# Splitting the scan's weights on GpSimd during the channel attention instead of during the two convolution networks

## The chip, the cores and the metric

The kernel runs on all 8 cores of one Trainium2 chip; each core holds one image of the batch of 8 and runs the same program. The metric is the device time, in microseconds, of the slowest core.

## The reference, cut to what matters

Four layers in a row, each added to its own input, each fed with a group norm of x (16 groups of 3 channels), on x of 8 x 48 x 64 x 64:

```
x = x + L0(_gn(x))   # channel attention: 1x1 conv, depthwise 3x3 -> q, k, v (48 channels, 8 heads of 6);
                     # q, k divided by their length over the 4096 pixels;
                     # softmax(q k^T * 6**-0.5) over 6 x 6 per head, times v, 1x1 conv
x = x + L1(_gn(x))   # 1x1 conv to 288, depthwise 3x3 -> q, k, v of 96; 8x8 patches:
                     # irfft2(rfft2(q) * rfft2(k)); layer norm over channels, gamma, beta; v * that; 1x1 conv
x = x + L2(_gn(x))   # as L1 with its own weights
x = x + L3(_gn(x))   # scan: row n+1 = row + conv1d(row n, 48x48x5): down, up, right, left
```

The scan's three sets of weights (down, right, left) are 48 x 48 x 5 each. The length of q, a sum of q*q over all pixels, is what GpSimd's squares below are for.

## The kernel before, in words

**Phases.** Setup and group norm, channel attention (to about 66 us of the profiled run), the first network L1 (to about 158 us), the second, L2 (to about 247 us), and the scan (to the end). An image is cut into 8 slabs (`SLABS`) of 8 rows, each of 4 blocks (`BLOCKS`) of 128 pixels.

**The attention, per block b = 0 to 31.** TensorE runs the 7 passes of a 3x3 convolution (L820) into one of 4 PSUM banks. ScalarE copies half of it (`fold_in`, L1206), VectorE adds the halves into `qk0` and `v_pix` (`fold`, L1592 and L1593) and counts `att_evac`. TensorE may start a block when the block four before it has been folded (L815). TensorE also sums the products q k^T (L780). For each pair j of blocks GpSimd squares q (`square_pair`, L601) and adds it to `q_total` (L604); the last two blocks are squared one by one (`square_last`, L610). Between pairs, GpSimd issues loads: `gated` says after which pair, j = 1, 4, 7 and 10. The fold of block b waits until the pair that used its place in `qk0`, a ring of 8 blocks, has been squared.

**The attention's end.** TensorE's program goes on in this order: the last products, a transpose of v, a small product for the length of k (L837), then a wait for all of GpSimd's squares, then the length of q:

```
pe.wait_ge(q_added, SUMMED_PAIRS - 1)
pe.wait_ge(q_squared, SUMMED_PAIRS + 2)
```

(L838 and L839), 4 small products (L842), x into PSUM (`keep_x`, L846, needed in any case), the product of the softmax with the projection (L853) and the mix (L857). The softmax runs on VectorE and ScalarE beside `keep_x`.

**The scan's weights.** The scan multiplies in three bf16 parts. Part 0 is ScalarE's cast of `w_scan` (L1217), made after block 28 (`SCAN_CAST_AT`). Parts 1 and 2 are made by GpSimd, in 12 pieces of 112 x 384: for each of three ways, a subtraction (L633), a cast (L635), a subtraction (L637) and a cast (L639). In both networks one piece follows GpSimd's three multiplications and additions of a slab (`gain`, L652 to L656), in the slabs o = 1 to 6. TensorE first needs the parts at the scan (`pe.wait_ge(scan_w, 3)`).

**A slab of a network.** TensorE's order in a slab: two of four blocks of the convolution (9 passes L897, 2 passes L905), the projection (L941), the spectra (L915), `inverse` (L923) of the slab before, `turn` (L933). VectorE multiplies the spectra (L1644 to L1650); L1650, the last of these, writes `joined`, for which `inverse` waits.

Of the kernel before, what the change touches and what calls it, by code (L numbers as in the profile page):

```python
# [26 lines left out]
SLABS = H // SLAB_ROWS  # L27
PAIRS = SLABS // 2
BLOCKS = SLAB // 128
STAGED = SLAB_ROWS + 2  # L30
SLOTS = 3
# [13 lines left out]
SPAN = HALF + C  # L45
# [12 lines left out]
PASSES, TAPS, ATT_PASSES = 11, 9, 7  # L58
# [5 lines left out]
def build(nc, d):  # L64
    ctx = ExitStack()
    with ctx:
# [34 lines left out]
        gains = put("gains", 4, CQ)  # L101
# [16 lines left out]
        w_scan = put("w_scan", 9, 128)  # L118
# [34 lines left out]
        whole_dft = place("whole_dft", 128)  # L153
# [17 lines left out]
        def sem(name):  # L171
            return ctx.enter_context(nc.semaphore(name))
# [4 lines left out]
        rows_var, rows_std_ready = sem("rows_var"), sem("rows_std_ready")  # L177
        w_scale_ready, rows_scale_ready, w_shift_ready, bias_done, ones_scaled = sem("w_scale_ready"), sem("rows_scale_ready"), sem("w_shift_ready"), sem("bias_done"), sem("ones_scaled")
        tap_table_loaded, pw0_loaded, taps_spread, taps_copied, staged_act = sem("tap_table_loaded"), sem("pw0_loaded"), sem("taps_spread"), sem("taps_copied"), sem("staged_act")
        first_loaded, att_loaded, loaded = sem("first_loaded"), sem("att_loaded"), sem("loaded")  # L180
        raw_loaded = [None, sem("raw1_loaded"), sem("raw2_loaded")]
        x_in = [sem(f"x_in{e}") for e in range(PAIRS)]
        cleared, dve_step, pool_step = sem("cleared"), sem("dve_step"), sem("pool_step")
# [7 lines left out]
        parts, t_ready, c_ready = sem("parts"), [sem(f"t_ready{k}") for k in range(SLOTS)], [sem(f"c_ready{k}") for k in range(SLOTS)]  # L191
# [106 lines left out]
        def moved(phase, o):  # L298

            slabs = [(n // SLABS, n % SLABS) for n in range(phase * SLABS + o + 1)]  # L300
            before = [moves(*at) for at in slabs if slot_of(*at) == slot_of(phase, o)]
            return 16 * sum(t for t, c in before), 16 * sum(c for t, c in before)
# [31 lines left out]
        MIX_ORDER = (0, 1, PAIRS - 1, 2)  # L334
        PRODUCT_PIECES = 4
        PRODUCTS_AT = (3, 7, 15, 23)
        SCAN_CAST_AT = 28
        LATER_PRODUCTS_AT = (1, 2, 4, 5)
        CENTRE_TAPS = [slice(1, 2), slice(4, 8, 3)]
        LEFT_TAPS, RIGHT_TAPS = slice(0, 7, 3), slice(2, 9, 3)  # L340
# [11 lines left out]
        SPLIT = 5  # L352

        def taps_load(l, rows):
            return raws[l][:, rows, :], d[f"taps{l}"][rows, :].partition_broadcast(128)

        def small_load(l):
            return raws[l][:, TAPS:, :], d[f"raw_small{l}"]

        RAW_LOADS = 3  # L360
        SUMMED_PAIRS = SLABS * BLOCKS // 2 - 1

        FIRST_LOADS = [(first_consts[:, :], d["first_consts"])]
        TABLE_PIECES = [slice(0, 3), slice(3, 6), slice(6, ATT_PASSES)]
        ATT_LOADS = [(small48[0:C, :], d["small48"]), (eye_and_inverse[:, :, :], d["eye_and_inverse"])]
        LOADS = [
            (w_scan[0:SPAN], d["w_scan"]), (whole_dft[:, :], d["whole_dft"]), (gains[:, :, :], d["gains"].partition_broadcast(128)),
            (w_outT_both[0:CQ, :, :], d["w_outT"]), (b_out_both[:, :], d["b_out"]), (weight_groups[:, :, :], d["weight_groups"])]

        OUT_PARTS = 8  # L370
# [199 lines left out]
        def _(pool):  # L570
# [12 lines left out]
            def raw_load(l, load):  # L583
                pool.dma_start(*load).then_inc(raw_loaded[l], 16)
# [21 lines left out]
            def square_last(b):  # L606

                pool.wait_ge(att_evac, b + 1)
                q = qk0[:, b % QK_RING, 0:C]
                pool.tensor_tensor(q_square[:, (SUMMED_PAIRS) % 2, b % 2, :], q, q, ALU.mult).then_inc(q_squared, 1)  # L610

            gated = {1: ATT_LOADS, 4: LOADS[0:1], 7: LOADS[1:2], 10: LOADS[2:]}
            for j in range(SUMMED_PAIRS):
                square_pair(j)
                for dst, src in gated.get(j, []):
                    pool.dma_start(dst, src).then_inc(att_loaded if j == 1 else loaded, 16)
                if j == SUMMED_PAIRS - 2:
                    pool.wait_ge(t_ready[(SLABS - 1) % SLOTS], moved(0, SLABS - 1)[0])
                    raw_load(2, small_load(2))
            for b in range(2 * SUMMED_PAIRS, SLABS * BLOCKS):  # L620
                square_last(b)
            pool.wait_ge(c_ready[(SLABS - 1) % SLOTS], moved(0, SLABS - 1)[1])
            raw_load(2, taps_load(2, slice(0, SPLIT)))
            raw_load(2, taps_load(2, slice(SPLIT, TAPS)))

            def split_scan_weights(n):

                step, way = n % 4, slice(3 * (n // 4), 3 * (n // 4) + 3)
                whole, rest, first, second = w_scan[0:SPAN, way, :], w_rest[0:SPAN, way, :], w_part[0][0:SPAN, way, :], w_part[1][0:SPAN, way, :]
                if n == 0:  # L630
                    pool.wait_ge(scan_first, 2)
                if step == 0:
                    then_wait(pool.tensor_tensor(rest, whole, first, ALU.subtract))  # L633
                elif step == 1:
                    then_wait(pool.tensor_copy(second, rest))  # L635
                elif step == 2:
                    then_wait(pool.tensor_tensor(whole, rest, second, ALU.subtract))  # L637
                else:
                    pool.tensor_copy(w_part[2][0:SPAN, way, :], whole).then_inc(scan_w, 1)  # L639

            SCAN_PIECES = 12

            def gain(l, i):
                m, o, blk = i + l * SECOND_HALF, slab_of(i), blocks_of(i)
# [36 lines left out]
            for l in range(2):  # L681
                pool.wait_ge(lo_bottom, l + 1)
                wait_slot(pool, l + 1, 1)
                move_centre(pool, l + 1, 1)
                move_middle(pool, l + 1, 1)
                if l == 0:
                    for t in (rows_in, cols_in):
                        pool.dma_start(t[C:HALF, :, :], d["ones_rows"]).then_inc(ones_in, 16)
                pool.wait_ge(staged, (l + 1) * SLABS + 2)
                pool.wait_ge(right_ready, l + 2)  # L690
                move_sides(pool, l + 1, 1)
                for o in range(SLABS + 1):
                    run(gain, l, o - 2)
                    if 0 < o <= SCAN_PIECES // 2:
                        split_scan_weights(SCAN_PIECES // 2 * l + o - 1)
                    if o == SLABS - 1:
                        gains_ahead(l)
                gain(l, FIRST_HALF)
                if l == 0:
                    then_wait(pool.memset(turn_part[:, :, :, :], 0.0))  # L700
                    for pw in range(2):
                        src = slice(HALF * pw, HALF * pw + C)
                        for parity in range(2):
                            pool.tensor_copy(turn_part[src, pw, parity, HALF * parity:HALF * parity + C], eye[src, src]).then_inc(turn_built, 1)
                            pool.wait_ge(turn_built, 2 * pw + parity + 1)
# [375 lines left out]
        def _(act):  # L1081
# [119 lines left out]
            for o in range(SLABS):  # L1201
                for k in range(BLOCKS):
                    b = BLOCKS * o + k
                    act.wait_ge(att_conv, b + 1)
                    wait(act, att_evac, b - 1)
                    act.copy(fold_in[:, b % 2, :], ps_att[b % QKV_BANKS][:, 3 * C:6 * C]).then_inc(att_half, 1)  # L1206
                    if k == 0 and o % 2 and o // 2 + 2 < PAIRS:
                        normalise_x(o // 2 + 2)
                    if b in (5, 9, 13):
                        act.copy(taps_c[ONES:128, b // 4 - 1], ones_row[ONES:128, :].unsqueeze(1).broadcast_to([128 - ONES, STAGED, W]))  # L1210
                    if k == 2 and o + 2 < SLABS:
                        shift_middle(o + 2)
                    if b == SCAN_CAST_AT:
                        act.wait_ge(att_loaded, 16 * len(ATT_LOADS))
                        act.wait_ge(loaded, 16 * len(LOADS))
                        act.copy(one_part[:, :], eye).then_inc(scan_first, 1)
                        act.copy(w_part[0][0:SPAN], w_scan[0:SPAN]).then_inc(scan_first, 1)  # L1217
                    if k == 0 and o >= 3 and o % 2:
                        save_v((o - 3) // 2)
# [113 lines left out]
            for h, par, rows in ((0, 0, FIRST_ROWS), (0, 0, OTHER_ROWS), (0, 1, OTHER_ROWS), (1, 0, ALL_ROWS), (1, 1, ALL_ROWS)):  # L1333
                src, dst = spread_of(h, par, rows)
# [694 lines left out]
```

## Time and profile before

| | |
|---|---|
| median of 3 runs | 395.58 us (395.06 to 398.26) |
| the profiled execution | 394.95 us |
| its slowest core's span (core 2) | 393.1 us; the eight cores 389.4 to 393.1 us |
| around the span | 1.85 us |
| busy share PE, VectorE, ScalarE, GpSimd | 92%, 72%, 47%, 46% |
| mean granted clock of TensorE, by core | 0.957 to 0.972 |

Times inside the profile are microseconds from the start of core 2's first instruction. The profile comes from one execution, which is 0.63 us shorter than the median of the runs. Engines are named PE (TensorE), DVE (VectorE), ACT (ScalarE), POOL (GpSimd) and SP (SyncE). A clock of 1.0 is 2.4 GHz, one of 0.5 is 1.2 GHz.

### The profile page before, as it was taken

The page shows a single profiled execution, that of the slowest core. Times are in us where ns is not written, and L with a number is a line of the kernel's source. Part 1 is how long each engine was busy: PE and PEld are TensorE (multiplying, and loading weights), DVE is VectorE, ACT ScalarE, POOL GpSimd, SP SyncE. Part 2 cuts the span into 40 slices and gives each one's busy share as a digit, 9 for nine tenths or more (in the row PEclk, how much of TensorE's full clock was granted, in tenths as well). Part 3 has the DMA queues.
Part 4 walks back from the last instruction along what each step waited for, and adds up shares of the span by engine and source line. Part 5 has one row for each costly group of instructions (what it writes and reads, how often), then busy time and mean ns, then how long its engine had stood idle before and what let it go on. Part 6 is the DMA issues. An engine that isn't in the chain of part 4 may idle for free.

```text
span 393.1 us, 13515 instructions; the slowest of 8 cores (389.4 to 393.1 us)
## 1 busy us (share of the span) xinstructions
PE 362.7 (92%) x5087; PEld 324.0 (82%) x5087; DVE 283.2 (72%) x1274; ACT 185.1 (47%) x522; POOL 181.7 (46%) x414
## 2 busy tenths in 40 slices
PE   3589999897999998997999996999999999999996
PEld 3579995786888874896888882899999989999995
DVE  5865736867877887737776768577777787777775
ACT  3767457744666665454655565582134461111110
POOL 7235740404333364213433365255555545556774
PEclk9999999998999995599999999689999999999999
DMA  5767544452232310144232100000000000000101
GB/s 144 205 156 166 125 93 149 95 110 59 59 57 59 58 17 2 41 92 82 59 57 60 16 0 3 4 3 4 4 5 4 3 4 5 3 4 9 31 24 33
DMA packets 15188, 20.69 MB, mean 53 GB/s; under 512 B 8441, under 2 KB 9497, under 8 KB 15090
## 3 DMA queue, kind: packets, MB, share of 16 engines
q1 hardware_dynamic: 13200, 14.69, 17.3%
q0 software_dynamic: 1552, 4.77, 5.3%
q8 instruction: 40, 0.66, 0.7%
q10 hardware_dynamic: 370, 0.35, 0.4%
q14 instruction: 26, 0.21, 0.2%
HBM read 6.94 MB, written 0.79 MB: 20 GB/s over the span
## 4 chain that ended last, share of the span: by engine, by line
PE 35%; POOL 19%; DVE 17%; issue 17%; DMA 6%; ACT 4%; SPq 1%; POOLq 1%; DVEq 0%; ACTq 0%
POOL below L725 18%; PE bank L897 8%; PE bank L820 7%; PE bank L915 4%; PE bank L923 3%; DVE joined L1650 3%; DMA taps<-xh 2%; PE bank L905 2%; DMA x_rows<-in_x 2%; DVE other L1645 2%; PE bank L933 2%; PE bank L941 2%; PE bank L780 2%; DVE joined L1648 2%; DMA taps_c<-taps 1%
## 5 line engine op out<-in xcount | busy, mean ns | idle before, releaser
L988 PE MATMUL bank<-fronts,w_part 112*128 112x32 bf16 x2274 | 117.0, 181 | 1.7 <-DVE fronts L1823 0.7
L725 POOL TENSOR_TENSOR below<-fronts 112x64 f32<-112x64 f32 (+1 forms) x256 | 74.9, 293 | 63.1 <-DVE fronts L1823 56.2
L988 PEld LDWEIGHTS bank<-fronts,w_part 112*128 112x128 bf16 x2274 | 91.5, 97 | 4.7 <-DVE fronts L1823 1.4
L897 PE MATMUL bank<-w_conv,taps 128*128 128x288 f32 x504 | 81.9, 308 | 0.0
L1010 PE MATMUL bank<-fronts,w_part 112*128 112x64 bf16 (+1 forms) x1155 | 80.1, 196 | 0.0
L1823 DVE TENSOR_TENSOR fronts<-bank,below 112x32 f32<-112x32 f32 x508 | 76.7, 188 | 2.1 <-PE bank L988 0.6
L897 PEld LDWEIGHTS bank<-w_conv,taps 128*128 128x128 f32 x504 | 71.2, 190 | 4.4 <-ACT v_ring L1251 0.4
L1010 PEld LDWEIGHTS bank<-fronts,w_part 112*128 112x128 bf16 x1155 | 57.9, 98 | 0.0
L652 POOL TENSOR_TENSOR z<-z,gains 128x384 f32<-128x384 f32 x12 | 12.4, 1034 | 76.2 <-ACT z L1270 76.2
L1250 ACT COPY qk_now<-bank 128x192 f32<-128x192 f32 x64 | 21.1, 331 | 28.9 <-PE bank L905 25.9
L1044 PE MATMUL bank<-fronts,one_part 112*128 112x128 bf16 (+3 forms) x196 | 33.4, 227 | 0.3 <-DVE fronts L1823 0.3
L820 PE MATMUL bank<-w_att,taps 128*128 128x288 f32 x196 | 27.6, 297 | 0.0
L820 PEld LDWEIGHTS bank<-w_att,taps 128*128 128x128 f32 x196 | 26.1, 188 | 0.0
L915 PE MATMUL bank<-qk_now,whole_dft 128*128 128x384 f32 (+1 forms) x72 | 23.8, 452 | 0.1
L1360 ACT COPY cols_in<-bank 48x64 f32<-48x64 f32 (+1 forms) x68 | 15.8, 233 | 17.1 <-PE bank L1044 15.8
L905 PE MATMUL bank<-w_conv,taps_c 128*128 128x288 f32 x112 | 23.4, 296 | 0.4 <-DMA taps_c<-taps 0.4
L1270 ACT ACTIVATE z<-bank,ln_shift,ln_rstd 128x96 f32<-128x96 f32 x60 | 21.3, 443 | 0.9 <-DVE ln_shift L1669 0.9
L923 PE MATMUL bank<-joined,eye_and_inverse 128*128 128x384 f32 (+1 forms) x36 | 15.6, 518 | 6.2 <-DVE joined L1650 5.7
L1705 DVE SCALAR_TENSOR_TENSOR x_rows<-bank,b_out,x_rows 64x512 f32<-64x512 f32 (+1 forms) x18 | 12.3, 685 | 11.4 <-PE bank L941 8.7
L1655 DVE BATCH_NORM_STATS2 bank<-bank 128x6 f32<-128x96 f32 x64 | 12.4, 259 | 9.3 <-PE bank L923 9.3
L1815 DVE TENSOR_TENSOR fronts<-bank,rows_in 112x32 f32<-112x32 f32 x63 | 12.1, 192 | 9.5 <-PE bank L988 2.9
L905 PEld LDWEIGHTS bank<-w_conv,taps_c 128*128 128x128 f32 x112 | 17.7, 188 | 0.6 <-DMA taps_c<-taps 0.6
(233 smaller groups left out, 642.6 us busy)
## 6 DMA issues: line engine op xcount, KB each, us to landing
taps<-xm SPq DMA_DIRECT2D x20, 160.0 KB, 2.4
taps<-xh SPq DMA_DIRECT2D x35, 80.0 KB, 2.2
taps<-xm SPq DMA_DIRECT2D x21, 63.0 KB, 2.2
taps_c<-taps SPq DMA_DIRECT2D x14, 80.0 KB, 2.5
taps_c<-taps SPq DMA_DIRECT2D x14, 72.0 KB, 2.6
raw<-in_raw_small SPq DMA_DIRECT2D x1, 720.0 KB, 7.0
raw<-in_taps SPq DMA_DIRECT2D x1, 720.0 KB, 9.0
raw<-in_raw_small POOLq DMA_DIRECT2D x1, 720.0 KB, 4.5
```

The source lines that it names most:

```text
L725: pool.tensor_tensor(below[0:SPAN, s % BELOWS, at:, :], fronts[0:SPAN, s % FRONTS, at:2, 1:1 + U], upper(s, at, 2 - at)[:, :, 1:1 + U], AL ...
L820: mm = pe.matmul(ps_att[b % QKV_BANKS][:, 0:6 * C], att_pixels(p, o % SLOTS, k), flat(w_att[:, p]), start=(p == 0), stop=(p == ATT_PASSES ...
L897: pe.matmul(ps_qkv[b % 2][:, 0:3 * CQ], pass_pixels(p, slot_of(l + 1, o), b), w_conv[:, p, :], start=(p == 0), stop=False)
L905: mm = pe.matmul(ps_qkv[b % 2][:, 0:3 * CQ], pass_pixels(p, slot_of(l + 1, o), b), w_conv[:, p, :], start=False, stop=(p == PASSES - 1))
L915: pe.matmul(spectrum_out(i, n), whole_dft[:, :], qk_now[:, o % 2, blk, c0:c0 + CQ], start=True, stop=True).then_inc(f_done, 1)
L923: pe.matmul(inverse_out(i)[:, span(i, CQ)], inverse_dft, joined[:, span(i, CQ)], start=True, stop=True).then_inc(inv_done, 1)
L988: mm = pe.matmul(out, w_part[part][0:SPAN, 3 * way + du, :], front[:, :, du:du + U], start=first and du == 0, stop=last and du == 2, skip_ ...
L1010: pe.matmul(rest_out(m, part, len(piece)), w_part[order][0:SPAN, 3 * way_to(m - LAG * part) + du, :], front[:, :, du:du + U], start=order ...
L1044: mm = pe.matmul(sum_bank(run_, i)[:, (s - at) * U:(s - at + here) * U].rearrange("p (n u) -> p n u", u=U), one_part[0:SPAN, :], upper(s, ...
L1250: act.copy(qk_now[:, o % 2, k, :], ps[:, 0:2 * CQ])
L1270: act.activation(z[:, slab_of(i) % 2, k, :], inverse_out(i)[:, k * CQ:(k + 1) * CQ], ACT.Identity, bias=ln_shift[:, k:k + 1], scale=ln_rst ...
L1823: dve.tensor_tensor(fronts[0:SPAN, m % FRONTS, part, 1:1 + U], ps[0:SPAN, at:at + U], below[0:SPAN, (m - LAG) % BELOWS, part - 1, :], ALU. ...
```

## The change

- GpSimd's 12 pieces leave the two networks. Two pieces follow each of the pairs j = 8 to 13 of the attention (blocks 16 to 27), behind that pair's square and sum and behind the loads that are issued there, and ahead of pair j + 1.
- The load of `w_scan` is issued after pair 3, not pair 4, and has a semaphore of its own, `scan_loaded`.
- ScalarE's casts (`one_part`, and part 0 of the weights) move from block 28 to block 14, behind `shift_middle(5)`, and wait for `scan_loaded` and no longer for all loads.

```
-        SCAN_CAST_AT = 28
+        SCAN_CAST_AT, SCAN_PIECES_FROM = 14, 8
...
+        SCAN_LOADS = [(w_scan[0:SPAN], d["w_scan"])]
         LOADS = [
-            (w_scan[0:SPAN], d["w_scan"]), (whole_dft[:, :], d["whole_dft"]), ...
+            (whole_dft[:, :], d["whole_dft"]), ...
...
-            gated = {1: ATT_LOADS, 4: LOADS[0:1], 7: LOADS[1:2], 10: LOADS[2:]}
+            gated = {1: ATT_LOADS, 3: SCAN_LOADS, 7: LOADS[0:1], 10: LOADS[1:]}
             for j in range(SUMMED_PAIRS):
                 square_pair(j)
                 for dst, src in gated.get(j, []):
-                    pool.dma_start(dst, src).then_inc(att_loaded if j == 1 else loaded, 16)
+                    pool.dma_start(dst, src).then_inc({1: att_loaded, 3: scan_loaded}.get(j, loaded), 16)
+                if j >= SCAN_PIECES_FROM and 2 * (j - SCAN_PIECES_FROM) < SCAN_PIECES:
+                    for n in range(2):
+                        split_scan_weights(2 * (j - SCAN_PIECES_FROM) + n)
                 if j == SUMMED_PAIRS - 2:
                     pool.wait_ge(t_ready[(SLABS - 1) % SLOTS], moved(0, SLABS - 1)[0])
                     raw_load(2, small_load(2))
...
                 for o in range(SLABS + 1):
                     run(gain, l, o - 2)
-                    if 0 < o <= SCAN_PIECES // 2:
-                        split_scan_weights(SCAN_PIECES // 2 * l + o - 1)
...
                     if b == SCAN_CAST_AT:
                         act.wait_ge(att_loaded, 16 * len(ATT_LOADS))
-                        act.wait_ge(loaded, 16 * len(LOADS))
+                        act.wait_ge(scan_loaded, 16 * len(SCAN_LOADS))
```

## Rows read from the trace of the kernel before

**Rows 1.** The page, parts 1 and 2: TensorE's busy time; its granted clock in 40 slices

```profile
PE 362.7 (92%) x5087; PEld 324.0 (82%) x5087; DVE 283.2 (72%) x1274; ACT 185.1 (47%) x522; POOL 181.7 (46%) x414
...
PEclk9999999998999995599999999689999999999999
```

**Rows 2.** Timeline of PE around the squares (start us, us, engine, line, operation, count)

```profile
57.45 0.34 PE L842 MATMUL bank<-ones,q_total 128*48 128x1 f32 x4
...
57.90 3.27 PE L846 MATMUL bank<-x_rows,eye_and_inverse 128*128 128x512 f32 x8
```

**Rows 3.** Timeline of POOL, 42 to 57 us (in brackets: idle us, releaser)

```profile
42.24 0.52 POOL L601 TENSOR_TENSOR q_square<-qk 128x96 f32<-128x96 f32 x1
...
45.13 0.35 POOL L601 TENSOR_TENSOR q_square<-qk 128x96 f32<-128x96 f32 x1 [0.84 <-DVE v_pix L1593]
...
49.63 0.34 POOL L601 TENSOR_TENSOR q_square<-qk 128x96 f32<-128x96 f32 x1 [0.57 <-DVE v_pix L1593]
50.05 0.39 POOL L604 TENSOR_TENSOR q_total<-q_total,q_square 128x96 f32<-128x96 f32 x1
51.48 0.35 POOL L601 TENSOR_TENSOR q_square<-qk 128x96 f32<-128x96 f32 x1 [1.03 <-DVE v_pix L1593]
...
55.62 0.34 POOL L601 TENSOR_TENSOR q_square<-qk 128x96 f32<-128x96 f32 x1 [2.80 <-DVE v_pix L1593]
...
56.38 0.49 POOL L610 TENSOR_TENSOR q_square<-qk 128x48 f32<-128x48 f32 x2
```

**Rows 4.** Groups of POOL by form: two of the four steps of a split

```profile
L633 POOL TENSOR_TENSOR w_rest<-w_scan,w_part 112x384 f32<-112x384 f32 x3 | 2.8, 930 | 0.0
...
L635 POOL CAST w_part<-w_rest 112x384 bf16<-112x384 f32 x3 | 1.8, 614 | 0.0
```

**Rows 5.** Timeline of ACT: two block copies near 38.7 us, and the cast

```profile
38.68 0.46 ACT L1206 COPY fold_in<-bank 128x144 f32<-128x144 f32 x2
...
53.32 1.15 ACT L1217 CAST w_part<-w_scan 112x1152 bf16<-112x1152 f32 x1
```

**Rows 6.** DMA view of 32 to 34 us (KB, us from issue to landing)

```profile
w_scan<-in_w_scan POOLq DMA_DIRECT2D x1, 504.0 KB, 5.9
```

**Rows 7.** Timeline of all engines, first network, a slab whose split is a subtraction

```profile
104.05 0.93 POOL L637 TENSOR_TENSOR w_scan<-w_rest,w_part 112x384 f32<-112x384 f32 x1
...
104.33 1.06 DVE L1650 TENSOR_TENSOR joined<-joined,other 128x384 f32<-128x384 f32 x1
...
104.89 0.43 PE L905 MATMUL bank<-w_conv,taps_c 128*128 128x288 f32 x2
...
105.45 0.91 PE L923 MATMUL bank<-joined,eye_and_inverse 128*128 128x384 f32 x2
```

**Rows 8.** The same a slab later, whose split is a cast

```profile
114.19 0.43 PE L905 MATMUL bank<-w_conv,taps_c 128*128 128x288 f32 x2
...
114.46 0.81 PE L923 MATMUL bank<-joined,eye_and_inverse 128*128 128x384 f32 x2
```

**Rows 9.** Timeline of all engines around the longest wait of PE

```profile
93.06 0.99 POOL L656 TENSOR_TENSOR z<-z,v_ring 128x384 f32<-128x384 f32 x1
93.35 1.12 DVE L1650 TENSOR_TENSOR joined<-joined,other 128x384 f32<-128x384 f32 x1
94.00 0.83 POOL L635 CAST w_part<-w_rest 112x384 bf16<-112x384 f32 x1
...
94.52 1.01 PE L923 MATMUL bank<-joined,eye_and_inverse 128*128 128x384 f32 x1 [1.98 <-DVE joined L1650]
```

**Rows 10.** Windows view, 93 to 99 us, of cores 0 and 2

```profile
core 0: us, PE busy (x) PEld busy (x) DVE busy (x) ACT busy (x) POOL busy (x), PEclk, DMA share, GB/s
93.00:99.00 6.00, 5.78 (x35) 4.82 (x36) 4.65 (x16) 3.11 (x11) 1.52 (x2) 1.00 0.24 55
...
core 2: us, PE busy (x) PEld busy (x) DVE busy (x) ACT busy (x) POOL busy (x), PEclk, DMA share, GB/s
93.00:99.00 6.00, 4.48 (x19) 3.71 (x20) 3.89 (x15) 0.83 (x4) 1.77 (x2) 0.72 0.03 6
```

More of the change, by code:

```diff
@@ L179, in build @@
         tap_table_loaded, pw0_loaded, taps_spread, taps_copied, staged_act = sem("tap_table_loaded"), sem("pw0_loaded"), sem("taps_spread"), sem("taps_copied"), sem("staged_act")
-        first_loaded, att_loaded, loaded = sem("first_loaded"), sem("att_loaded"), sem("loaded")
+        first_loaded, att_loaded, scan_loaded, loaded = sem("first_loaded"), sem("att_loaded"), sem("scan_loaded"), sem("loaded")
         raw_loaded = [None, sem("raw1_loaded"), sem("raw2_loaded")]
@@ L365, in build @@
         ATT_LOADS = [(small48[0:C, :], d["small48"]), (eye_and_inverse[:, :, :], d["eye_and_inverse"])]
+        SCAN_LOADS = [(w_scan[0:SPAN], d["w_scan"])]
         LOADS = [
-            (w_scan[0:SPAN], d["w_scan"]), (whole_dft[:, :], d["whole_dft"]), (gains[:, :, :], d["gains"].partition_broadcast(128)),
+            (whole_dft[:, :], d["whole_dft"]), (gains[:, :, :], d["gains"].partition_broadcast(128)),
             (w_outT_both[0:CQ, :, :], d["w_outT"]), (b_out_both[:, :], d["b_out"]), (weight_groups[:, :, :], d["weight_groups"])]
@@ L610, in square_last @@
                 pool.tensor_tensor(q_square[:, (SUMMED_PAIRS) % 2, b % 2, :], q, q, ALU.mult).then_inc(q_squared, 1)
-            gated = {1: ATT_LOADS, 4: LOADS[0:1], 7: LOADS[1:2], 10: LOADS[2:]}
-            for j in range(SUMMED_PAIRS):
-                square_pair(j)
-                for dst, src in gated.get(j, []):
-                    pool.dma_start(dst, src).then_inc(att_loaded if j == 1 else loaded, 16)
[L617 to L624, printed above, removed]
             def split_scan_weights(n):
@@ L641, in _ @@
             SCAN_PIECES = 12
+            gated = {1: ATT_LOADS, 3: SCAN_LOADS, 7: LOADS[0:1], 10: LOADS[1:]}
+            for j in range(SUMMED_PAIRS):
+                square_pair(j)
+                for dst, src in gated.get(j, []):
+                    pool.dma_start(dst, src).then_inc({1: att_loaded, 3: scan_loaded}.get(j, loaded), 16)
+                if j >= SCAN_PIECES_FROM and 2 * (j - SCAN_PIECES_FROM) < SCAN_PIECES:
+                    for n in range(2):
+                        split_scan_weights(2 * (j - SCAN_PIECES_FROM) + n)
+                if j == SUMMED_PAIRS - 2:
+                    pool.wait_ge(t_ready[(SLABS - 1) % SLOTS], moved(0, SLABS - 1)[0])
+                    raw_load(2, small_load(2))
+            for b in range(2 * SUMMED_PAIRS, SLABS * BLOCKS):
+                square_last(b)
+            pool.wait_ge(c_ready[(SLABS - 1) % SLOTS], moved(0, SLABS - 1)[1])
+            raw_load(2, taps_load(2, slice(0, SPLIT)))
+            raw_load(2, taps_load(2, slice(SPLIT, TAPS)))
             def gain(l, i):
```

## The prediction

> **What bounds the kernel now.** I read the page's busy shares first. TensorE is busy 92% of the span and its granted clock is at or near 1.0 almost everywhere [rows 1], so work taken from GpSimd gains only where TensorE waits for GpSimd, or for something that GpSimd holds up. The question is thus local: which of TensorE's waits do the 12 pieces lengthen where they stand now, and which wait do they meet in their new place. For the first I went through the timeline of a slab of the networks and looked at what ends ahead of `inverse` (L923). For the second I read the timelines of TensorE and GpSimd at the end of the attention, where TensorE's program waits for every square that GpSimd makes.
>
> **What leaves the networks.** TensorE waits nowhere for a piece there (the parts are first needed at the scan), and GpSimd waits for ScalarE between slabs, so the pieces' own time is off the path. What they cost is a collision. In the slab at 104 us the subtraction L637 starts at 104.05 and takes 0.93 us, to 104.98; VectorE's L1650 starts at 104.33 and ends 0.41 us after the piece has ended, with 1.06 us in all [rows 7]. TensorE starts its last L905 ahead of `inverse` at 104.89 and `inverse` at 105.45, 0.56 us on [rows 7]. One slab later, where the piece is a short cast, the same two starts are 0.27 us apart (114.19 and 114.46) [rows 8], which is TensorE's own pace. So a subtraction costs TensorE 0.56 - 0.27 = 0.29 us and a cast nothing. Six of the pieces are subtractions; two of them, the first of each network (o = 1), stand ahead of the first `gain` and clear of L1650. That leaves four: **4 x 0.29 = 1.2 us saved**.
>
> There is one more collision, at the longest wait of TensorE, 1.98 us [rows 9]. L1650 takes 1.12 us there, and two instructions of GpSimd touch it: `gain`'s L656, from 93.06 to 94.05, and a piece, the cast at 94.00. L1650 ends at 94.47, which is 0.42 us after L656, and the cast is the one that is stretched, to 0.83 us [rows 9]. Whoever comes second waits for the whole of the first. L656 stays, so removing the cast gives nothing here, and the wait of 1.98 us stays too.
>
> The Trainium skill has this rule (SBUF — State Buffer, "Who interferes with whom"): VectorE with two inputs in SBUF and a GpSimd instruction that reads SBUF use one pair of ports, and the later one is blocked until the first has finished. The trace agrees, with 0.41 and 0.42 us left of L1650 behind the end of GpSimd's instruction. If the two shared the ports in proportion, part of the excess at 94 us would belong to the cast as well, and the saving would be nearer 1.5 than 1.2 us; the rule speaks for the smaller credit. It also speaks against the new place, where VectorE copies and adds in SBUF too.
>
> **What comes into the attention.** The rows give 0.93 us for a subtraction (L637 takes the same [rows 7]) and 0.61 us as the mean of a cast, of which one of three was stretched to 0.83 us [rows 4, 9]; an undisturbed cast is thus (3 x 0.614 - 0.83) / 2 = 0.5 us. Six subtractions and six casts are 6 x 0.93 + 6 x 0.5 = 8.6 us. Each piece but every fourth is followed by a wait for itself; the hand-over between L601 and L604, which has such a wait, is 0.08 us (49.63 + 0.34 to 50.05) [rows 3]. Nine of these are 0.7 us. Where there is no such wait instructions overlap by some 0.05 us, which takes 0.15 us off. **9.2 us** in all.
>
> GpSimd's idle time that can take them, from pair 8 on, is 0.84 + 0.57 + 1.03 + 2.80 = **5.24 us** [rows 3]; between 45 and 49 us it issues four loads and has no more. All pieces are ahead of pair 14 in its program, so the 2.80 us ahead of that pair can be used in full. What does not fit is 9.2 - 5.24 = 4.0 us. The last square now ends at 56.38 + 0.49 = 56.87 us [rows 3]; it moves to 60.8 us. TensorE comes to the products that need the squares (L842) at 57.45 us [rows 2], 0.6 us after the last square. This small slack is all the cover there is. The new wait is 60.8 - 57.45 = **3.4 us**.
>
> What is queued behind that wait on TensorE: L842, the 3.27 us of `keep_x` (L846) [rows 2], the product L853 and the mix. None needs the squares but L842, and all are held by program order. ScalarE's root of q's length, and the softmax behind it, start from L842 as well, so both branches move by the same amount and nothing catches up. The group norm, the weights of L1 and its first slab follow from the mix. I count the 3.4 us in full.
>
> The bounds: without hand-overs and with 8.6 us, 2.8 us. Above, collisions with VectorE's copies and two-input operations in SBUF between 45 and 48 us, where there are a few; two at the 0.5 us by which L1650 was lengthened [rows 7] give 4.4 us.
>
> **The clock.** The wait of 1.98 us is followed on core 2 by a stretch from 93 to 99 us at a mean clock of 0.72, which at the two levels 1.0 and 0.5 is 0.28 x 6 = 1.7 us of TensorE's time lost; core 0 has the same wait at the same place of its program and stays at 1.00 [rows 10]. Of the eight rows of that view four show 0.72 and four 1.00. The new wait is longer, by half even if the end of the attention comes somewhat later, and stands ahead of `keep_x`, which TensorE has to itself. I take the fall as likely on the slowest core, three to one: **1.7 us**, with 0 and 1.7 us as the ends.
>
> **The cast and the load.** ScalarE's cast of 1.15 us [rows 5] and the small one leave block 28 and come to block 14. At the end nothing is gained by it: the last block's fold depends on TensorE's last convolution. In the middle, ScalarE copies blocks 15 and 16 from 38.68 us on [rows 5] and would do so at least 1.15 us later; TensorE's block 19 waits for block 15's fold. TensorE could lose up to about 1 us there. The load of `w_scan` takes 5.9 us to landing [rows 6]; it is issued one pair earlier than now, which puts its landing near 38 us, and the cast would start behind the copy that is at 38.68 us now [rows 5]. It is close, and a late landing adds to the same delay. I cost all this at nothing in the sum, because the cover is the new wait of 3.4 us itself: if TensorE comes later to L842, it waits less there. Without that cover it is up to 1 us. The folds of VectorE wait for squares of four pairs before, and GpSimd's lateness stays under two pairs until block 27; no wait. The loads of L2's raw weights go out about 3 to 4 us later, behind the pieces; their users are in L1's slabs, well behind. The load of `whole_dft` and the four others keep their places.
>
> **The sum.** +3.4 - 1.2 + 1.7 = +3.9 us. The profiled execution took 394.95 us, span 393.1 us, and would take 398.9 us; the median of the runs is 0.63 us above it: 395.58 + 3.9 = **399.5 us**.
>
> **The rivals.**
> (A) The forecast: the squares are late and the clock falls. 399.5 us, own range 398.6 to 400.4. Chance 0.55.
> (B) The squares are late and the clock stays. A granted clock of 1.0 after the wait, as on four cores after the one of 1.98 us [rows 10]. +3.4 - 1.2 = +2.2, 397.8 us. Chance 0.20.
> (C) More goes wrong in the attention: collisions at the upper bound (+1.0), and the load of `w_scan` landing so late that TensorE's delay is no longer covered (+1). 401.5 us. For it speaks that load and cast are within a microsecond; against it, that the wait at L842 covers most. Chance 0.12.
> (D) Faster: TensorE does not wait for the squares, because GpSimd's pieces fit. The place is L838, the price is 0 there, and the saving of 1.2 us is left: 394.4 us. It decides at 5.24 + 0.6 = 5.8 us: if the twelve pieces cost less than that, they are hidden. The rows make them 9.2 us, so this needs pieces that run much faster beside TensorE's attention than beside the networks, or squares that need no longer be waited for. Chance 0.13, with what I have not seen.
>
> A clock rule is weighed with B: the Trainium skill (TensorE: Matmul & The Clock Gate, "What's actually happening") says that throttled is the default state and activity releases it. By it any long wait leads to A and none to B; the four rows at 1.00 after 1.98 us show that such a wait need not.
>
> **How the numbers follow.** About 1% (4 us) is what a measurement of this kernel can tell from no change; that is 391.6 and 399.5 us. A lies half on either side of the upper mark, C above, B and D within. Slower 0.28 + 0.12 = 0.40, faster 0.03 for a D in which the clock falls of the networks vanish too, within 0.57. The range leaves out D and the top of C: 396.6 to 401.3 us.
>
> **What the profile would show.** The last L610 at 60 to 61.5 us; L842 of TensorE 3 to 4 us later than now with an idle time ahead of it of 2 to 3.5 us that ends with GpSimd's square; pieces back to back between 43 and 59 us and no idle time of GpSimd there; L1650 near 0.56 us at the four places and `inverse` 0.27 us behind L905; L1650 still 1.1 us at the longest wait of the networks; a granted clock of 0.5 right behind the new wait. The prediction is wrong if L842 starts before 59 us, or if the time saved in the networks is well above 1.2 us because something other than L1650 gains.

## The result

| | before | after |
|---|---|---|
| median of 4 runs | 395.32 us (393.35 to 398.26) | 400.87 us (399.08 to 401.65) |
| the profiled execution | 394.95 us | 400.83 us |
| span of its slowest core | 393.1 us (core 2) | 399.0 us (core 3) |

The ratio of the times is 1.013, with a 95% interval of 1.0085 to 1.0175. The change makes the kernel slower, by 5 us (3.4 to 6.9 us). Forecast were 399.5 us and a range of 396.6 to 401.3 us. In a few executions of any kernel here, changed or not, some cores show a lower clock throughout and the time is some 4% longer (410.71 us beside a median of 394.38, both of the kernel before); the ratios and their intervals leave such executions out.

The page of the changed kernel, with span, busy shares, the clock in 40 slices, and the head of the chain of waits by line:

```profile
span 399.0 us, 13518 instructions; the slowest of 8 cores (393.0 to 399.0 us)
...
PE 366.3 (92%) x5087; PEld 326.4 (82%) x5087; DVE 281.2 (70%) x1274; ACT 185.2 (46%) x522; POOL 182.2 (46%) x414
...
PEclk9999996999899999589999997599999989999999
...
POOL below L727 18%; PE bank L899 12%; PE bank L917 4%; PE bank L925 3%; PE bank L907 3%; POOL q_square L602 2%; POOL q_total L605 2%; DMA x_rows<-in_x 2%; PE bank L874 2%; PE bank L935 2%; PE bank L943 2%; PE bank L848 2%; PE bank L752 1%; DMA taps_c<-taps 1%; DVE joined L1652 1%
```

GpSimd's squares (L602 and L605, 2% each) are in the chain now; before, the squares were not among its lines. The clock's row has a dip in its seventh slice, 60 to 70 us, that was not there [rows 1].

**TensorE at the end of the attention**, timeline of core 3, which answers to [rows 2]:

```profile
58.09 0.28 PE L839 MATMUL bank<-a,ones 48*48 48x48 f32 x2
62.15 0.45 PE L844 MATMUL bank<-ones,q_total 128*48 128x1 f32 x4 [3.77 <-POOL q_square L611]
...
62.85 5.65 PE L848 MATMUL bank<-x_rows,eye_and_inverse 128*128 128x512 f32 x8
...
69.27 3.61 PE L859 MATMUL bank<-v_chan,mix_w 96*128 96x512 f32 x8
```

The product for k's length ends at 58.38 us. Then TensorE waits 3.77 us, the releaser is GpSimd's L611 (its last square), and the products that need the squares start at 62.15. `keep_x` (L848) takes 5.65 us, where it took 3.27 [rows 2]. The mix (L859) starts 7.12 us behind the squares' products; before, this was 4.5 us on every core.

**GpSimd in the attention**, timeline of core 3, which answers to [rows 3]:

```profile
44.21 0.92 POOL L620 TENSOR_TENSOR w_rest<-w_scan,w_part 112x384 f32<-112x384 f32 x1
...
46.55 0.92 POOL L624 TENSOR_TENSOR w_scan<-w_rest,w_part 112x384 f32<-112x384 f32 x1
47.53 0.64 POOL L626 CAST w_part<-w_scan 112x384 bf16<-112x384 f32 x1
48.13 0.58 POOL L602 TENSOR_TENSOR q_square<-qk 128x96 f32<-128x96 f32 x1
48.79 0.92 POOL L605 TENSOR_TENSOR q_total<-q_total,q_square 128x96 f32<-128x96 f32 x1
...
61.52 0.49 POOL L611 TENSOR_TENSOR q_square<-qk 128x48 f32<-128x48 f32 x2
```

From 43.12 to 62.01 us GpSimd has no idle time of more than the hand-overs (the short gap to an instruction that waits for the one before it, 0.06 to 0.08 us). The idle times of [rows 3] are gone and the last square ends at 61.52 + 0.49 = 62.01 us, not at 56.87. The pieces take what the rows gave, by form, which answers to [rows 4]:

```profile
L620 POOL TENSOR_TENSOR w_rest<-w_scan,w_part 112x384 f32<-112x384 f32 x3 | 2.8, 919 | 0.0
...
L622 POOL CAST w_part<-w_rest 112x384 bf16<-112x384 f32 x3 | 1.5, 502 | 0.2
```

But some instructions of GpSimd are stretched, above all L605 at 48.79 (0.92 us, elsewhere 0.39) and L602 at 48.13 (0.58, elsewhere 0.35). VectorE's timeline has the partners:

```profile
46.86 0.94 DVE L1562 CAST taps<-xh 32x630 fp32r<-32x630 f32 x1
47.82 0.69 DVE L1507 CAST taps<-taps 96x630 fp32r<-96x630 f32 x1
...
48.71 0.74 DVE L1584 TENSOR_TENSOR raw<-raw 96x576 f32<-96x576 f32 x1
```

L1584 at 48.71 holds L605 up; its two inputs are in SBUF. The cast L1562 takes 0.94 us beside the piece at 46.55; its median over the run is 0.48.

**The clock behind the wait**, windows view from 61 to 69 us with TensorE alone, core 3 (here the columns are PE busy, granted clock, DMA share, GB/s):

```profile
core 3: us, PE busy (x), PEclk, DMA share, GB/s
61.00:69.00 8.00, 6.85 (x19) 0.58 0.74 206
```

The eight cores have in this view mean clocks of 0.58, 0.62, 0.64, 0.64, 0.64, 0.72, 0.79 and 0.80. Before, every core had 1.00 from 57 to 65 us. So the clock fell to its lower level (0.5, which is 1.2 GHz) on every core. On core 3 the mean from 60.8 to 67.7 us is 0.51: the lower level began inside the wait, 1.35 us before TensorE had work again.

**ScalarE's cast at block 14**, timeline of core 3:

```profile
38.98 0.30 ACT L1218 CAST one_part<-eye_and_inverse 128x128 bf16<-128x128 f32 x1
39.18 1.15 ACT L1219 CAST w_part<-w_scan 112x1152 bf16<-112x1152 f32 x1
40.24 0.45 ACT L1208 COPY fold_in<-bank 128x144 f32<-128x144 f32 x2
```

The casts start at 38.98, right behind what precedes them in ScalarE's program, so the load had landed. The copies of blocks 15 and 16 follow at 40.24. VectorE's fold of block 15 needs that copy, and GpSimd's square of pair 7 (blocks 14 and 15) needs the fold. It is the last square for which GpSimd has to wait before its first piece. GpSimd's timeline, before (core 2) and after (core 3):

```profile
40.11 1.09 POOL L601 TENSOR_TENSOR q_square<-qk 128x96 f32<-128x96 f32 x1 [1.37 <-DVE v_pix L1593]
...
40.99 1.09 POOL L602 TENSOR_TENSOR q_square<-qk 128x96 f32<-128x96 f32 x1 [1.96 <-DVE v_pix L1595]
```

The idle time ahead of it is 1.96 us where it was 1.37 (1.20 on most other cores), so this square comes some 0.6 us later than on core 2 before. Behind it GpSimd has no idle time left in which to catch up, so the last square is late by this as well.

**The networks.** The slab with the third piece of before, all engines, which answers to [rows 7]:

```profile
111.59 0.56 DVE L1652 TENSOR_TENSOR joined<-joined,other 128x384 f32<-128x384 f32 x1
...
112.15 0.43 PE L907 MATMUL bank<-w_conv,taps_c 128*128 128x288 f32 x2
...
112.42 0.81 PE L925 MATMUL bank<-joined,eye_and_inverse 128*128 128x384 f32 x2
```

VectorE's L1652 (L1650 of before) takes 0.56 us, not 1.06, and `inverse` (L925) starts 0.27 us behind the last L907, as in the undisturbed slab of [rows 8]. The longest wait, which answers to [rows 9]:

```profile
100.33 0.99 POOL L660 TENSOR_TENSOR z<-z,v_ring 128x384 f32<-128x384 f32 x1
100.61 1.12 DVE L1652 TENSOR_TENSOR joined<-joined,other 128x384 f32<-128x384 f32 x1
...
101.79 1.01 PE L925 MATMUL bank<-joined,eye_and_inverse 128*128 128x384 f32 x1 [1.97 <-DVE joined L1652]
```

There L1652 still takes 1.12 us behind `gain`'s L660, without any piece near it, and the wait is 1.97 us.

**Where the time went**, means over the eight cores of each profiled execution, from starts of TensorE's instructions in the timelines (us):

```
from / to                                   before  after   difference
start / product for k's length               56.99  57.70   +0.71
.. / products that need the squares           0.22   4.03   +3.81
.. / mix                                      4.50   6.78   +2.28
.. / first spectrum of L1                    19.86  19.85    0.0
.. / group norm of L2's weights              75.92  74.93   -0.99
.. / first spectrum of L2                    13.90  13.96   +0.06
.. / group norm of the scan                  75.39  74.29   -1.10
.. / end                                    144.38 144.22   -0.16
```

The sum is +4.6 us. Of the +0.71 in the first row, 0.55 us arises after TensorE's first turn of v (L786, at 32.5 us on core 2; L788 after), and the rest is when the cores started. The two networks together are 2.0 us shorter.

### The profile page after: what moved, and what is told of

Read it like the earlier page. It is cut to its first block, busy times and chain, and to the rows that moved or that the text cites. A ratio compares the mean times of both kernels' runs of the same rounds, so it can differ in the third digit from the quotient of the medians.

```text
span 399.0 us, 13518 instructions; the slowest of 8 cores (393.0 to 399.0 us)
## 1 busy us (share of the span) xinstructions
PE 366.3 (92%) x5087; PEld 326.4 (82%) x5087; DVE 281.2 (70%) x1274; ACT 185.2 (46%) x522; POOL 182.2 (46%) x414
## 4 chain that ended last, share of the span: by engine, by line
PE 34%; POOL 26%; issue 18%; DVE 12%; DMA 4%; ACT 3%; SPq 2%; POOLq 1%; DVEq 0%
POOL below L727 18%; PE bank L899 12%; PE bank L917 4%; PE bank L925 3%; PE bank L907 3%; POOL q_square L602 2%; POOL q_total L605 2%; DMA x_rows<-in_x 2%; PE bank L874 2%; PE bank L935 2%; PE bank L943 2%; PE bank L848 2%; PE bank L752 1%; DMA taps_c<-taps 1%; DVE joined L1652 1%
## 5 line engine op out<-in xcount | busy, mean ns | idle before, releaser
L907 PE MATMUL bank<-w_conv,taps_c 128*128 128x288 f32 x112 | 23.5, 296 | 0.4 <-DMA taps_c<-taps 0.4
L925 PE MATMUL bank<-joined,eye_and_inverse 128*128 128x384 f32 (+1 forms) x36 | 15.4, 511 | 5.2 <-DVE joined L1652 5.1
L907 PEld LDWEIGHTS bank<-w_conv,taps_c 128*128 128x128 f32 x112 | 17.7, 188 | 0.6 <-DMA taps_c<-taps 0.6
```

Source lines behind the costliest of these rows:

```text
L907: mm = pe.matmul(ps_qkv[b % 2][:, 0:3 * CQ], pass_pixels(p, slot_of(l + 1, o), b), w_conv[:, p, :], start=False, stop=(p == PASSES - 1))
L925: pe.matmul(inverse_out(i)[:, span(i, CQ)], inverse_dft, joined[:, span(i, CQ)], start=True, stop=True).then_inc(inv_done, 1)
```

## The experiments

Ratios are to the kernel before, on the same chip and in the same hour. "Squares" below is the time from the product for k's length to the products that need the squares, "mix" that from there to the mix, both as means of 8 cores.

### The cast and the load alone

```
-                if j >= SCAN_PIECES_FROM and 2 * (j - SCAN_PIECES_FROM) < SCAN_PIECES:
-                    for n in range(2):
-                        split_scan_weights(2 * (j - SCAN_PIECES_FROM) + n)
...
                     run(gain, l, o - 2)
+                    if 0 < o <= SCAN_PIECES // 2:
+                        split_scan_weights(SCAN_PIECES // 2 * l + o - 1)
```

> The changed kernel with the 12 pieces back in the networks: only the load of w_scan after pair 3 and ScalarE's casts at block 14 are left of the change. My theory (the loss is the wait for the squares behind the pieces, and the clock after it): no wait at the products that need the squares, TensorE there at most 1 us later than before, time as before within 0.3% (395 to 396.5 us). The rival (the load and the cast at block 14 hold up the attention) expects the end of the attention's products, which lay between 56.5 and 61 us after the change, at least 2 us later than before and the time 1% above before.

394.34 us against 394.38, ratio 1.0003 (0.9982 to 1.0024), which is -0.7 to +0.9 us. Squares 0.22, mix 4.51 us, the product for k's length at 57.22 us. The rival is out: it asked for 2 us and 1%. But the cast is not free. TensorE at blocks 16 to 19, before (core 3) and in this kernel (core 3):

```profile
36.11 3.95 PE L820 MATMUL bank<-w_att,taps 128*128 128x288 f32 x28
...
36.21 3.03 PE L821 MATMUL bank<-w_att,taps 128*128 128x288 f32 x21
39.53 1.20 PE L821 MATMUL bank<-w_att,taps 128*128 128x288 f32 x7 [0.29 <-DVE v_pix L1594]
```

(28 products are the 7 passes of four blocks.) They take 3.95 us before and 39.53 + 1.20 - 36.21 = 4.52 us here: block 19 waits for a fold (block 15's, by TensorE's program) and comes 0.57 us late. The start of a core varies by several us and hides this in absolute times. Counted from TensorE's first turn of v to the product for k's length, it is 24.7 to 24.8 us on seven of eight cores in the kernel before, and 25.3 us on most cores of every kernel that has the cast at block 14.

### TensorE kept active through the wait

```
+            pe.wait_ge(scan_first, 2)
+            keep_busy(50)
             pe.wait_ge(q_added, SUMMED_PAIRS - 1)
```

> The changed kernel with 50 further products of one_part (which TensorE uses elsewhere to stay active) between the product for k's length and the wait for the squares. My theory: the wait for the squares stays, its end is unchanged (GpSimd's last square at 60 to 62 us), but the clock is granted at 1.0 behind it, keep_x takes 3.3 instead of 5.7 us, and the mix starts 4.5 us behind the squares' products instead of 6.1 to 7.5: 2.3 us faster than the changed kernel, near 398.4 us. The rival (the clock behind the wait costs nothing that isn't hidden by the softmax on the other engines) expects no change of time.

396.86 us, ratio 1.0061 (1.0039 to 1.0083), about half of the changed kernel's loss. Timeline of TensorE:

```profile
59.41 2.96 PE L752 MATMUL bank<-one_part 128*128 128x128 bf16 x50
63.23 0.31 PE L846 MATMUL bank<-ones,q_total 128*48 128x1 f32 x4 [0.85 <-POOL q_square L611]
...
63.65 3.27 PE L850 MATMUL bank<-x_rows,eye_and_inverse 128*128 128x512 f32 x8
...
67.69 3.62 PE L861 MATMUL bank<-v_chan,mix_w 96*128 96x512 f32 x8
```

The products L752 fill most of the wait, the idle rest is 0.85 us, and `keep_x` is back at 3.27 us. Squares 4.06 us, so the wait for GpSimd is whole; mix 4.47 us. The difference of mix to the changed kernel, 6.78 - 4.47 = 2.3 us, is the price of the clock alone, and 1.0130 - 1.0061 = 0.0069, or 2.7 us (with the two intervals, give or take 2 us), agrees with it. The rival is out.

### One piece a pair

```
-                if j >= SCAN_PIECES_FROM and 2 * (j - SCAN_PIECES_FROM) < SCAN_PIECES:
-                    for n in range(2):
-                        split_scan_weights(2 * (j - SCAN_PIECES_FROM) + n)
+                if 0 <= j - SCAN_PIECES_FROM < SCAN_PIECES // 2:
+                    split_scan_weights(j - SCAN_PIECES_FROM)
...
                     run(gain, l, o - 2)
+                    if l == 1 and 0 < o <= SCAN_PIECES // 2:
+                        split_scan_weights(SCAN_PIECES // 2 + o - 1)
```

> The changed kernel with one piece a pair instead of two (pairs 8 to 13, 6 pieces), the other six in the second network as before. My theory: 6 pieces are 4.6 us and fit in GpSimd's 5.2 us of idle time and the 0.6 us of slack, so TensorE's wait ahead of the squares' products is under 0.3 us, the clock stays at 1.0 there, and the first network keeps its share of the saving (two subtractions, 0.6 us): 394.5 to 395.3 us. The rival (any piece in the attention delays the squares by its length) expects half of the loss, +2 us or more.

393.73 us, ratio 0.9979 (0.9955 to 1.0004). The same kernel was profiled a second time:

> A second look at the kernel with one piece a pair. As before: no wait of TensorE for the squares above 0.3 us, clock 1.0 there, the mix 4.5 us behind the squares' products, and only in the first network L1650 at 0.56 us.

The execution whose trace is read here took 398.09 us; one other took 411.31. Core 5 came to the product for k's length some 4 us behind the others, so the trace serves for waits and not for the time. Squares 0.22, mix 4.51 us, as before the change. On core 5 GpSimd's last two squares, and TensorE's products:

```profile
59.91 0.27 POOL L611 TENSOR_TENSOR q_square<-qk 128x48 f32<-128x48 f32 x1
60.45 0.27 POOL L611 TENSOR_TENSOR q_square<-qk 128x48 f32<-128x48 f32 x1 [0.27 <-DVE v_pix L1596]
```

```profile
61.34 0.28 PE L840 MATMUL bank<-a,ones 48*48 48x48 f32 x2
61.56 0.34 PE L845 MATMUL bank<-ones,q_total 128*48 128x1 f32 x4
...
62.01 3.27 PE L849 MATMUL bank<-x_rows,eye_and_inverse 128*128 128x512 f32 x8
```

GpSimd has idle time again ahead of its last square (0.27 us, for VectorE's fold) and TensorE starts L845 at 61.56, as soon as L840 lets it. Six pieces fit; the loss of the changed kernel is not one of "pieces in the attention" but of their number. On this core L1650's counterpart takes 0.56 us in the four slabs of L1 and up to 1.06 us in L2, where the pieces stayed.

### Nine pieces

```
+                for n in {8: (0, 1), 9: (2, 3), 10: (4, 5), 11: (6,), 12: (7,), 13: (8,)}.get(j, ()):
+                    split_scan_weights(n)
...
                     run(gain, l, o - 2)
+                    if l == 1 and 3 < o <= 6:
+                        split_scan_weights(5 + o)
```

> The changed kernel with 9 pieces in the attention (two behind pairs 8 to 10, one behind pairs 11 to 13), the last three in the second network. My theory, a capacity of 5.2 us of idle time and 0.6 us of slack: 9 x 0.77 = 6.9 us, so TensorE waits 1 to 1.5 us for the squares on every core; after so short a wait the clock stays at 1.0, and keep_x takes 3.3 us. With 1.2 us saved in the networks the time is that of before within 0.2%. The rival (the wait costs little by itself, and the fall of the clock comes with any wait there) expects the clock at 0.5 behind it and 1 to 2 us more.

397.88 us, ratio 1.0077 (1.0045 to 1.011). My expectation missed, in both of its numbers and in the time. The wait is 2.0 us on the cores' mean, not 1 to 1.5, and the clock fell on seven of eight cores, as the rival had it. The capacity of 5.2 and 0.6 us left out the 0.6 us by which the cast holds up pair 7, the stretched instructions around 48 us, and 0.15 us from GpSimd's last square to TensorE's start. The slowest core:

```profile
58.65 0.28 PE L840 MATMUL bank<-a,ones 48*48 48x48 f32 x2
60.94 0.45 PE L845 MATMUL bank<-ones,q_total 128*48 128x1 f32 x4 [2.01 <-POOL q_square L611]
...
61.64 5.98 PE L849 MATMUL bank<-x_rows,eye_and_inverse 128*128 128x512 f32 x8
```

`keep_x` takes 5.98 us behind a wait of 2.01 us. Mix is 6.11 us in the mean, and 4.47 us on the one core whose clock stayed (mean clock 1.00 from 61 to 69 us; the others 0.62 to 0.90). With 6, 9 and 12 pieces the squares' time is 0.22, 2.28 and 4.03 us.

### Three of four keep_x ahead of the wait

```
             for e in range(PAIRS - 1):
                 keep_x(e)
+            pe.wait_ge(q_added, SUMMED_PAIRS - 1)
+            ...
```

> The changed kernel with three of the four keep_x of TensorE put ahead of the wait for the squares instead of behind it. My theory, in which both branches behind the wait move (keep_x, and the softmax on the other engines): TensorE waits under 1 us for the squares, then some 2.5 to 3 us for the softmax, and the mix starts 3.5 to 5 us later than in the kernel before instead of 6 to 8: 1.5 to 3 us faster than the changed kernel. The rival (keep_x alone was held up, the softmax would not have been late) expects the mix within 1 us of before.

400.41 us (4 runs), ratio 1.0125 (1.0068 to 1.0182), as slow as the changed kernel. The 1.5 to 3 us that I expected did not come. Timeline of core 3:

```profile
59.72 2.84 PE L842 MATMUL bank<-x_rows,eye_and_inverse 128*128 128x512 f32 x6
63.57 0.31 PE L850 MATMUL bank<-ones,q_total 128*48 128x1 f32 x4 [1.00 <-POOL q_square L611]
...
66.97 0.58 PE L855 MATMUL bank<-small,attn 48*96 48x64 f32 x2 [2.28 <-DVE attn L1625]
...
68.49 5.40 PE L859 MATMUL bank<-v_chan,mix_w 96*128 96x512 f32 x8
```

The waits are as my theory had them: 1.00 us for the squares, then 2.28 us for the softmax (VectorE's attn). From the squares' products to the mix it is 4.89 us instead of 6.78. But the fall of the clock is not spared: it comes later, behind the second wait, and lies over the mix, 5.40 instead of 3.61 us, and from the mix to the first spectrum it is 21.83 instead of 19.85 us. So 1.9 us won ahead of the mix were given back behind it. That the softmax was late by itself is shown, since TensorE waits for it here with `keep_x` out of the way.

### All pieces behind the squares

```
             raw_load(2, taps_load(2, slice(SPLIT, TAPS)))
+            for n in range(SCAN_PIECES):
+                split_scan_weights(n)
```

> The changed kernel with all 12 pieces behind GpSimd's last square and its loads, where it is idle for 10.9 us before its next load. My theory, by capacity: no wait for the squares, TensorE at the squares' products as in the kernel before. The pieces then lie beside the softmax on VectorE, whose small operations can be blocked by a piece for up to 0.9 us each; TensorE has 0.2 us to spare there, so the mix comes 0.5 to 2.5 us later than before, and with 1.6 us saved in the networks the time is within 0.3% of before. The rival (whoever comes first blocks the other only at L1650's kind of operation, with two long inputs in SBUF) expects no delay of the mix and the full gain: 1.6 us faster than before.

393.83 us, ratio 0.9974 (0.9945 to 1.0004). Squares 0.22 us, and mix 5.14 us, 0.64 us later than before on all cores. Timeline of VectorE on core 2, three operations of the softmax:

```profile
59.18 0.41 DVE L1614 TENSOR_SCALAR a<-a 48x48 f32<-48x48 f32 x1 [1.17 <-ACT a L1224]
...
60.70 0.45 DVE L1620 SCALAR_TENSOR_TENSOR a<-a,r,small 48x48 f32<-48x48 f32 x1
...
62.12 0.47 DVE L1624 TENSOR_SCALAR attn<-a,r 48x96 f32<-48x96 f32 x1
```

They took 0.18, 0.26 and 0.26 us in the kernel before. The pieces lengthen them, though L1614 and L1624 read only one small tile in SBUF. L1614, for one, starts at 59.18 beside a piece that runs from 58.61 to 59.53, and ends at 59.59. The rival is out, and the delay lies at the lower end of what I expected.

### The pieces wait for joined

```
                     if 0 < o <= SCAN_PIECES // 2:
+                        pool.wait_ge(joined_done, o + l * PIECES)
                         split_scan_weights(SCAN_PIECES // 2 * l + o - 1)
```

(to the kernel before; the attention is untouched)

> The kernel before, with one wait added: GpSimd starts each piece in the networks only after VectorE has written joined (L1650) of the slab. No piece goes into the attention. My theory (the networks' gain is four L1650 freed of a subtraction, 0.29 us of TensorE each): L1650 takes 0.56 us in the slabs where it took 1.05, the networks are together 1.2 us shorter, 394.2 us. The rival (the networks gained through something else, such as GpSimd's lower load) expects no gain.

392.68 us, ratio 0.9961 (0.9933 to 0.9989). A slab of L1 on core 2:

```profile
100.77 0.56 DVE L1651 TENSOR_TENSOR joined<-joined,other 128x384 f32<-128x384 f32 x1
...
101.25 0.88 DVE L1531 SCALAR_TENSOR_TENSOR xm<-xh,first_consts,x_rows 128x640 fp32r<-128x640 f32 x1
...
101.33 0.43 PE L906 MATMUL bank<-w_conv,taps_c 128*128 128x288 f32 x2
101.41 1.50 POOL L637 TENSOR_TENSOR w_scan<-w_rest,w_part 112x384 f32<-112x384 f32 x1 [0.87 <-DVE joined L1651]
...
101.60 0.81 PE L924 MATMUL bank<-joined,eye_and_inverse 128*128 128x384 f32 x2
```

VectorE's L1651 is undisturbed, `inverse` (L924) 0.27 us behind L906, and now the piece is the one that waits: it starts beside VectorE's next operation, L1531, and takes 1.50 us instead of 0.93. TensorE does not wait for it. It was run a second time:

> The kernel whose pieces wait for joined in the networks, a second time, on the chip of the run beside it. As before: ratio 0.996, the median 1.6 us under that of the kernel before.

394.30 us, ratio 0.9966 (0.9942 to 0.9991).

### Six pieces in the attention and six behind the softmax

```
+                if 0 <= j - SCAN_PIECES_FROM < SCAN_PIECES // 2:
+                    split_scan_weights(j - SCAN_PIECES_FROM)
...
             raw_load(2, taps_load(2, slice(SPLIT, TAPS)))
+            pool.wait_ge(att_dve, 2)
+            for n in range(SCAN_PIECES // 2, SCAN_PIECES):
+                split_scan_weights(n)
```

> The changed kernel with six pieces in the attention (one behind each of pairs 8 to 13) and the other six behind the softmax: GpSimd waits for VectorE's attn and then has some 7 us until its next load. My theory: no wait for the squares, no softmax operation of VectorE lengthened, the mix 4.5 us behind the squares' products, and the networks 1.6 us shorter than before (four subtractions at 0.3 us of wait and 0.1 us of TensorE's restart each): 1.6 us faster than before, ratio 0.996. The rival (pieces anywhere in the attention cost in another way) expects 1 us less gain than in the kernel whose pieces wait for joined.

394.02 us, ratio 0.9979 (0.9955 to 1.0002), beside 394.30 us of the kernel above on the same chip. Squares 0.21, mix 4.51 us, no L1650 disturbed. The two are equal within the measurement, which could not tell the rival's 1 us either; its trace shows no cost of the pieces. But this kernel keeps the cast at block 14, and TensorE comes 0.57 us late by it, as in the cast alone. The kernel whose pieces wait for joined has the gain without the loss; this one has the gain and a small rest of the loss.

## Why the prediction was right, and where its sizes were off

**The bound and the place.** The forecast said that the pieces do not fit into GpSimd's idle time of the attention, that TensorE's program would wait at the squares and that both branches behind would move. The profile shows this, and 6, 9 and 12 pieces show that it is a matter of capacity. Nothing caught up. One step failed, that the cast is covered, and two sizes were low: the delay at the squares and the clock.

**The delay at the squares, 3.4 us forecast, 4.4 us measured.** The forecast counted how much later than now TensorE starts the products that need the squares. TensorE waits 3.8 us for them and reaches the wait 0.57 us later than before, together 4.4 us, the upper bound that I had given. (Counted from TensorE's first turn of v, L842 moves from 24.9 to 29.4 us and the last square's end from 24.4 to 29.2 us, on most cores.) Three of the signs that I named are missed by this: the last L610 at 62.0 and not by 61.5 us, L842 more than 4 us later, and the idle time above 3.5 us.

The step that failed is the cast. I put it at nothing, because a late TensorE would only wait less at L842. But it also holds up the fold that GpSimd's pair 7 waits for, by some 0.6 us, and GpSimd has no idle time behind that. The cover for the cast was GpSimd's lateness, and the cast made GpSimd later too. So it costs some 0.6 us in the changed kernel as it does alone. This is read from the traces; no run has the twelve pieces in the attention without the early cast.

The rest is smaller. The last square moved by 4.8 us and not 3.9: 0.6 by the cast and 0.3 by GpSimd's work. The work is what the rows gave, plus 0.9 us by which L602, L605 and a cast are stretched beside VectorE's operations around 47 to 49 us (0.23, 0.53 and 0.14), less 0.6 us that hand-overs, load issues and the undisturbed pieces took less than I had counted. And TensorE starts 0.14 us behind the end of the last square (62.01 to 62.15), which the sum left out.

**The clock, 1.7 us forecast, 2.3 us measured (2.6 us on the slowest core).** I priced one fall as long as the one behind the wait of 1.98 us [rows 10]. Behind 3.77 us of waiting the lower level lasted longer: on the slowest core the mean clock from 60.8 to 67.7 us is 0.51, which covers `keep_x` from its start at 62.85 on, 4.8 of its 5.65 us. The chance of three to one for a fall was too low as well: all eight cores had it, and seven of eight with nine pieces, where the wait was about as long as the one in L1, behind which four of eight cores kept their clock. So the length of a wait alone did not decide it, and I cannot say from these runs what else did.

**The credit, 1.2 us forecast, 1.6 us measured.** Four L1650 are freed of a subtraction, as forecast; the cast in front of the longest wait gave nothing. But I compared starts of `inverse` only. From one `inverse` to the next, the slabs of L1 take 9.31, 9.02, 9.18 and 9.02 us with the pieces and 9.03, 8.91, 8.91 and 8.91 us without, and those of L2 save 0.8 us in the same way. The 0.29 us is in each slab with a subtraction; a further 0.11 us is in the slab behind it, because the stalled `inverse` itself takes 0.91 us [rows 7] and an unstalled one 0.81 us [rows 8]. Both rows stood in the forecast, and I read only their starts. 4 x (0.28 + 0.11) = 1.6 us. The kernel whose pieces wait for joined shows the credit alone: 1.5 us by its ratio (0.4 to 2.6 us). The table of means has 2.0 us for the networks. Some 0.2 us of the difference is that the clock fell behind the longest wait on three cores and not on four; the rest is not explained.

**The sum** with the measured terms is 4.4 + 2.3 - 1.6 = +5.1 us, beside the ratio's 5.1 us (3.4 to 6.9) and the cores' mean of +4.6 us. Without the clock's term it is +2.8 us, beside 2.4 us (1.5 to 3.3) for the kernel with TensorE kept active. The forecast had +3.9. It was low by 1.0 us at the squares and by 0.6 us at the clock, and the credit, low by 0.4 us, took part of that back, which is luck.

**The rule of the port pair** (the Trainium skill, SBUF — State Buffer, "Who interferes with whom") gave the smaller credit at the longest wait, and the trace agrees: L1652 takes 1.12 us there with no piece near, behind L660. The same section names copies, casts and `tensor_scalar` in VectorE's two-port modes as possible users of the pair. The softmax's two `tensor_scalar` operations (L1614 and L1624), lengthened from 0.18 to 0.41 and from 0.26 to 0.47 us beside the pieces, fit that.

**The rivals.** D (it fits) holds with six pieces and not with twelve. B (no fall) held on no core of the changed kernel. C's collisions came in part, its late load did not: on core 3 the load landed ahead of the cast. That TensorE's delay would go uncovered came true without it.

## What to carry to other kernels

Before work is moved to an engine that is "46% busy", add up that engine's idle time in the stretch it goes to, up to the last point at which somebody waits for what is queued behind it, and put the moved work beside it: 9.2 us did not fit into 5.2 us, 6.9 us did not, 4.6 us did. A delay elsewhere is covered by a wait only if it does not also delay the engine that is waited for; here the cast did. When two engines collide at the critical instruction, let the side with slack wait for it by a semaphore before it is moved anywhere; here one line gave the gain without a loss (ratios 0.9961 and 0.9966). A new wait of TensorE is priced twice, once for itself and once for the clock behind it, and reordering TensorE's work around such a wait can move the second part rather than remove it.

## What the runs showed of the hardware

- Behind waits of 3.6 to 3.8 us TensorE's granted clock fell on all eight cores, behind a wait of 1.9 to 2.0 us in the same place on seven, behind the wait of 1.98 us in L1 of the kernel before on four, and behind waits of 1.0 and 2.3 us in a row on all eight. 50 products of 128 columns inside the wait kept it at 1.0.
- A pair of products that started late for its input took 0.10 us longer than the same pair issued without a wait (L923, 0.91 against 0.81 us), beyond the wait itself.
- A subtraction of GpSimd that started while VectorE ran an operation with two inputs in SBUF (L1531) took 1.50 us instead of 0.93 us; the other way round VectorE's took 1.06 instead of 0.56 us.
